# First attention of a two-layer block: TensorE's loop over six batches replaced by a program written out for all 32

**Profile.** One profiled execution on the slowest core, in us unless ns is written; L12 is line 12 of the kernel. 1 busy time (PEld: TensorE's weight loads), 2 busy tenths in 40 slices (PEclk: granted clock), 3 DMA queues, 4 the chain that ended last, 5 costly groups with the idle time before them and its releaser, 6 DMA issues. The chain is left out here.

```text
span 4505.4 us, 102740 instructions
## 1 busy us (share of the span) xinstructions
PE 3831.0 (85%) x34578; PEld 2946.1 (65%) x34578; DVE 3457.5 (77%) x5405; ACT 2418.6 (54%) x4087; POOL 2745.0 (61%) x2148
## 2 busy tenths in 40 slices
PE   5659999999999999999997825892199999999945
PEld 3427777767777777777776813782167777777734
DVE  4658888878888887888885236645789999999957
ACT  4625555555555555555554014441168888888833
POOL 5667877767767776777871244345635555655532
PEclk8879999999999999999999957996599999999956
DMA  6257778868878787788774537764345545455410
GB/s 247 106 125 164 166 169 175 167 149 171 165 165 166 164 168 160 159 171 176 165 158 115 173 111 191 182 167 118 111 127 132 129 132 129 132 127 133 112 33 26
DMA packets 1236085, 657.20 MB, mean 146 GB/s; under 512 B 1087825, under 2 KB 1162449, under 8 KB 1230654
## 3 DMA queue, kind: packets, MB, share of 16 engines
q1 hardware_dynamic: 1218654, 606.60, 58.4%
q0 software_dynamic: 9216, 22.03, 1.7%
q10 hardware_dynamic: 7760, 22.55, 1.4%
HBM read 187.16 MB, written 142.34 MB: 73 GB/s over the span
## 5 line engine op out<-in xcount | busy, mean ns | idle before, releaser
L113 PE MATMUL a_pa<-a_pTh,a_ch 125*128 125x224 f16 x3072 | 798.3, 260 | 24.1 <-issue 12.4
L2024 POOL TENSOR_TENSOR b_pTl<-b_pe,b_pTh 125x1344 f16<-125x1344 f32 x192 | 539.8, 2812 | 427.6 <-ACT b_pTh L2083 393.5
L115 PE MATMUL a_pa<-a_pTh,a_cl 125*128 125x224 f16 x3072 | 797.6, 260 | 0.0
L114 PE MATMUL a_pa<-a_pTl,a_ch 125*128 125x224 f16 x3072 | 797.4, 260 | 0.0
L704 ACT ACTIVATE a_pr<-a_pr,a_nmax 112x1500 f32<-112x1500 f32 x256 | 395.1, 1543 | 561.5 <-DVE a_nmax L783 561.5
L832 POOL TENSOR_TENSOR a_ksq<-a_kb 125x512 f32<-125x512 f32 x384 | 434.4, 1131 | 282.3 <-DVE a_kb L765 207.4
L849 POOL TENSOR_TENSOR a_kb<-a_kb,a_rk 125x512 f32<-125x512 f32 x384 | 511.3, 1331 | 68.5 <-POOL a_kb L849 34.3
L783 DVE CUSTOM_DVE_ANT_0 a_pr<-a_ps,a_mask 112x1500 f32<-112x1500 f32 x256 | 439.6, 1717 | 128.7 <-PE a_ps L115 128.6
L797 DVE SCALAR_TENSOR_TENSOR a_pl<-a_pr,a_inv,a_ph 112x1500 f16<-112x1500 f32 x256 | 508.5, 1987 | 12.8 <-ACT a_ph L711 11.3
L2129 DVE TENSOR_REDUCE b_mx<-b_ps 112x3 f32<-112x1500 f32 x256 | 438.8, 1714 | 51.4 <-PE b_ps L2206 50.8
L2076 ACT ACTIVATE b_pe<-b_pt 125x448 f32<-125x448 f32 x768 | 393.3, 541 | 110.4 <-PE b_pt L2228 105.0
(11 more groups left out here) (377 smaller groups left out, 10823.2 us busy)
## 6 DMA issues: line engine op xcount, KB each, us to landing
b_ks<-b_kn SPq DMA_DIRECT2D x768, 93.8 KB
scratch_cT<-a_cT SPq DMA_DIRECT2D x64, 768.0 KB
b_cT<-scratch_cT SPq DMA_DIRECT2D x32, 1536.0 KB
a_ctx<-ctx SPq DMA_DIRECT2D x128, 360.0 KB
scratch_xd<-q_zero ACTq DMA_DIRECT2D x4, 4736.0 KB
scratch_yd<-e_y SPq DMA_DIRECT2D x74, 256.0 KB
scratch_oT<-a_ot SPq DMA_DIRECT2D x16, 896.0 KB, 4.5
m_oT<-scratch_oT SPq DMA_DIRECT2D x16, 896.0 KB
```

Of the source, the lines that this page charges most:

```text
L113: nc.tensor.matmul(out, a_hi, b_hi, start=start, stop=False)
L114: nc.tensor.matmul(out, a_hi, b_lo, start=False, stop=False)
L115: return nc.tensor.matmul(out, a_lo, b_hi, start=False, stop=stop)
L2024: nc.gpsimd.tensor_tensor(pTl[:, n % 2, :, 0:RP], pe_[:, n % NP], pTh[:, n % 2, :, 0:RP], ALU.subtract).then_inc(s["l_pool"], 1)
```

**Timings so far.**

| what | value |
|---|---|
| time, median of 3 runs | 4452.03 us (4446.91 to 4460.81) |
| span of the profiled execution | 4505.4 us |
| TensorE matmuls, busy | 3831.0 us (85%), 34578 instructions |
| VectorE busy | 3457.5 us (77%) |
| ScalarE busy | 2418.6 us (54%) |
| GpSimd busy | 2745.0 us (61%) |
| first score matmul of the first attention, last one | 306.7 us, 2437.6 us |

**Reference program.**

```python
def _rmsnorm(x, w, eps=EPS):
    xf = x.astype(jnp.float32)
    var = jnp.mean(xf * xf, axis=-1, keepdims=True)
    return (xf * jax.lax.rsqrt(var + eps)).astype(x.dtype) * w
# H 256, NH 16 query heads, NKV 4 key heads, HD 128; b 32, s 56, se 1500
q = (hidden_states @ Wq + bq).reshape(b, s, NH, HD).transpose(0, 2, 1, 3)
k = (encoder_hidden_states @ Wk + bk).reshape(b, se, NKV, HD).transpose(0, 2, 1, 3)
v = (encoder_hidden_states @ Wv + bv).reshape(b, se, NKV, HD).transpose(0, 2, 1, 3)
k = jnp.repeat(k, GROUPS, axis=1)
v = jnp.repeat(v, GROUPS, axis=1)
q = _rmsnorm(q, qn_w)
k = _rmsnorm(k, kn_w)
scores = jnp.einsum('bhsd,bhed->bhse', q, k) * scale + attention_mask[:, None, :, :]
probs = jax.nn.softmax(scores.astype(jnp.float32), axis=-1).astype(q.dtype)
out = jnp.einsum('bhse,bhed->bhsd', probs, v)
out = out.transpose(0, 2, 1, 3).reshape(b, s, NH * HD)
return out @ Wo
```

**Change tried.**

`rounds` gets an argument `written`. With it, the turns from -3 to 32 are all written out, with constants for batch numbers, and no loop is made. Only TensorE's call in the first attention uses it; the other four engines keep their loop of four passes. No step, order, tile or operand changes.

```diff
-def rounds(eng, steps, attend, work):
+def rounds(eng, steps, attend, work, written=False):
 
     def turn(batch):
         for kind, n, off in steps:
@@
             if exists(at, B):
                 (work if lead else attend)(kind, n, at)
 
+    if written:
+        for b in range(-3, B + 1):
+            turn((b, b % ROUND, b // ROUND))
+        return
     count = (B - 6) // ROUND
     for b in range(-3, 3):
         turn((b, b % ROUND, b // ROUND))
@@
-            rounds(pe, order["tensor"], attend, work)
+            rounds(pe, order["tensor"], attend, work, written=True)
```

**Outcome.** The edit saved 0.5% of the run time.

The kernel takes 4433.15 us (4430.85 to 4439.36, 4 runs) against 4453.55 us before (4446.91 to 4460.81, 4 runs): a ratio of 0.995 with a 95% interval of 0.9934 to 0.9967, so 20.4 us less (15 to 29 by the interval).

What follows compares the result with a forecast made beforehand. TensorE was taken to set the pace in the first attention, with all gain at its loop's three back edges. 14.4 us from stall and clock plus about 1 us a seam made about 17 us less: 4435 us, range 4418 to 4452 us.

Steps and rivals of the forecast that it cites:

- The stall and the clock: TensorE's three back edges, first attention: the written program removes 3.1 us stall and 1.7 us low clock each, 14.4 us.
- The whole price of a seam: First attention: a pass takes 408.6 us restart to restart, 397.9 us without a seam; 10.7 us each, 32 us for three.
- What holds the rest: At the seams: some 6 us each mostly stays, as VectorE's own loop stalls 3.59 us and TensorE awaits the score maximum.
- About 1 us a seam gained beyond that: TensorE's wait for VectorE's score maximum: entered without a cold clock, so about 1 us a seam is gained.
- The way to a slower kernel: Straight-line stalls like 2.78 us at 2451.55: five at 10.7 us cost 53 against 32 saved, about 4473 us; slower: 0.06.

**Why the prediction was right in its time, and wrong in one step.**

The main cause is the three times that TensorE jumped back to the start of its loop (a back edge; its place is called a seam). Each time it stood still for 3.1 to 3.3 us and then ran for some 3 us at half clock; matmul for matmul, the written program gained 10.2 us on the stalls and 6.3 us on the clock. With the loop kept but cut to two passes of twice the length, so that one back edge of three remained, the matmuls jumped ahead by 4.8 and 6.3 us where a back edge had gone, and by nothing where it was kept, behind a stall of 3.39 us.

**The stall and the clock, 14.4 us: right, a little low.** They came to 16.4 us. The forecast took the clock at 1.7 us a seam from the first one; the third measured 2.9 us.

**The whole price of a seam, 10.7 us, 32 us for three: a little low.** With the programs of four engines written out the stretch of the score matmuls fell from 2130.9 to 2093.1 us, 37.8 us less. The forecast took 397.9 us for a pass without a seam; with all four written out the same matmuls took 397.0, 395.8 and 395.8 us. Writing out TensorE's program alone, 20.4 us, gave just over half of the whole.

**What holds the rest: wrong.** The forecast left some 6 us a seam standing and gave VectorE's own loop as the reason, by the chain from its 3.59 us stall to TensorE's wait for the score maximum. That chain does exist: with TensorE written out VectorE's stall grew to 4.46 us at the first seam, and TensorE handed 4.1 us back in the wait behind it, over the three seams. But with VectorE's program written out too, the stretch took 2111.4 us against 2110.5 us and the kernel 0.9970 of the time before against 0.9950: nothing gained. With GpSimd's written out in its place the stretch took 2094.3 us and the kernel 0.9921 of the time before. GpSimd stalls for about 3 us at its own back edge, some 35 us behind the place of TensorE's, in the chain that normalises the keys, ahead of the transposes that TensorE must do; each of those stalls cost TensorE 3.6 to 3.8 us in the stretch just behind it. Behind the first, TensorE's waits of 1.8 us for transposed probabilities, 0.9 us for the low half of the turned keys and 0.6 us for the normalised keys are gone once GpSimd is written out. How GpSimd's stall leads to the first two is not traced. The page of before shows GpSimd busy for 61% and VectorE for 77%: the forecast named the busier engine and did not weigh GpSimd's back edge.

**About 1 us a seam gained beyond that: right in size only by chance.** The forecast said that TensorE would enter the wait for VectorE without a cold clock. In fact that wait grew and cost 0.9, 2.9 and 0.3 us; at the second seam the clock fell behind it, to 0.50 from 1315.1 to 1318.0 us. What made up for it are 8.5 us in the stretches between the seams, 7.1 us of them at three waits for transposed probabilities (1.25, 1.57 and 2.11 us, with the low clock behind the last) that the kernel before has and the kernel after has not. That the change removed these waits is not shown: with VectorE's program alone written out, and TensorE's a loop, they were 0.61, 1.73 and 1.06 us. One and the same written TensorE program stood between 0.8 us behind and 2.0 us ahead of the kernel before, ahead of the first seam, in five traces in which other engines differ. The arithmetic by which the loop computes its wait values in registers explains at most some 4 us: the loop of two passes, which keeps that arithmetic, gained 4.7 us in the same stretches, and at the two seams without a back edge what the written program did (4.8 and 6.3 us against 4.9 and 6.3 us).

**The way to a slower kernel: did not come.** It rested on a stall of 2.78 us in straight-line code near the phase's end. That stall is there with 2.7 to 2.9 us in all eight kernels, at the same matmul, whichever program is a loop, and the 24 batches newly written out show none. It was no sign of a general price of straight-line code; what it waits for stays open.

**The time.** 4435 us was forecast and 4433.15 us measured. The larger part of the sum, 14.4 of about 17 us, was read from TensorE's own seam and was borne out. That the rest came out is luck: 4.1 us handed back and 8.5 us gained elsewhere, neither of them in the sum, came close to the 3 us that it allowed. The size of what was left standing was about right, for the wrong reason.

One sign of what TensorE does in the stall is on the instruction queue. The transfers of the kernel before in the stall, 901.9 to 905.3 us (packets, MB, share):

```profile
q1 hardware_dynamic: 1373, 0.45, 77.5%
q8 instruction: 1, 0.02, 2.2%
q14 instruction: 2, 0.02, 2.0%
```

One packet of queue 8 falls into this stall, and one into each of the other two. Its share, 2.2% of 16 engines over 3.4 us, is 1.2 us, so it does not fill the stall of 3.09 us by itself. Over the whole execution that queue moved, before and then after:

```profile
q8 instruction: 280, 4.59, 0.5%
```

```profile
q8 instruction: 271, 4.44, 0.4%
```

Queue 8 is TensorE's: it alone changed when TensorE's program alone did (queue 14 kept its 175 packets), and with VectorE's alone written out it stayed at 280 while queue 14 fell to 166. The written program holds the loop's body four times over and yet moves 9 packets of 16 KB (4.59 MB / 280) less, so the loop's body had been fetched again in every pass. The Trainium skill's page "Runtime: NRT & Kernel Launch", section "Instruction fetch mechanics", says that instructions are fetched ahead in sequence only, and that a taken branch to a target outside the fetched blocks waits for a transfer. The trace agrees in place and order: a stall at each of the three jumps, none where the loop is left after its last pass, and a packet inside it. That the jump waits for this packet is not shown beyond that. The Trainium skill's page "Advanced Engine Details and Errata", section "Control Flow Timing", gives a compare-and-branch as about 108 ns; the 3.1 to 3.3 us measured here are far above that, so the time is not the branch's own.

**What to carry to other kernels.**

A loop whose body runs for hundreds of microseconds still paid at every back edge here, on each of three engines by itself: some 3 us of stall, and on TensorE the low clock behind it. On the engine that sets the pace, what a seam costs through all engines together can be sized beforehand, as the time of one pass from restart to restart less the time of the same work in a pass that was entered from above: 10.7 us here, against 12.6 us gained per seam with four programs written out. Writing out the pace-setting engine alone gave 6.8 us a seam.

Before an off-path engine is written out as well, find the wait that its stall leads to and see how much work stands between: here the engine with the lower busy share, whose stall lay some 35 us behind TensorE's, was worth 16 us and the busier one 1 us at most. Set the same instruction of two traces against each other; a list of waits alone names the wait that comes last at one place, not what the engine loses over the pass.

**What was not expected of the hardware.**

Stalls at the back edge are alike on three engines, whatever each does: 3.1 to 3.3 us on TensorE, 2.7 to 3.6 us on VectorE and 2.9 to 3.2 us on GpSimd in the kernel before, and none marked on ScalarE. Their worth was not alike: written out in this order, TensorE's program took 20.4 us off the stretch of the score matmuls, GpSimd's 16.2 us (2110.5 to 2094.3 us), VectorE's 0.9 us and ScalarE's 0.3 us; the last two are within what such traces differ by.

An idle stretch of about 3 us did not always lower TensorE's clock: in the kernel after, behind a wait of 2.95 us that ended at 910.54 us the granted clock stayed at 1.00, and behind one of 2.89 us that ended at 1315.14 us it fell to 0.50. In the kernel before it fell to 0.50 behind a wait of only 2.11 us, which ended at 1843.21 us. So the length of the wait alone does not decide it; what does stays open.
